# Two mixture-of-experts layers: direct f32 matmuls in place of three split passes

### Which function is being tuned?

```python
def _L2_ffn_ref(...):                       # l5: 8 experts, top 2, 352 wide
    ...
    for e in range(E):
        gate_up = x @ w_gate_up[e].T
        g, u = jnp.split(gate_up, 2, axis=1)
        inter = jax.nn.silu(g) * u
        out = out + inter @ w_down[e].T * comb[:, e:e + 1]

def _L3_ffn_ref(...):                       # l7: 64 routed experts, 128 wide; shared expert, 512 wide
    ...
    shared = jnp.einsum('ti,ih->th', relu2(jnp.einsum('th,hi->ti', x2d, w_up_shared)), w_down_shared)
    route_w = _route(x2d, gate_w, gate_bias)
    h = jnp.einsum('th,ehi->tei', x2d, w1_experts)
    a = relu2(h) * route_w[:, :, None].astype(x2d.dtype)
    routed = jnp.einsum('tei,eih->th', a, w2_experts)
    return (shared + routed).reshape(orig_shape)
```

### Which lines change?

The operands of `l5` and `l7` go to TensorE as plain f32, one matmul where there were three. The split buffers and the instructions that fill them are gone from all engines; GpSimd has no work left in the two layers. TensorE reads the weights where the loads put them, and in `l7` a ring slot is loaded again once the down products of its item are done. The four shared items of `l7` accumulate in four PSUM banks and are added to x once instead of four times; bank 4 + j now belongs to token pair j throughout. The quantized ctx, which `l5` wrote over the f32 activations `xnT`, has a buffer of its own.

```diff
+        k.wq_b = sb("wq_b", [P, NT * D], BF16)
...
# l5, TensorE
             def up(e, n):
-                pe.wait_ge(gu_lo_ready, e + 1)
...
-                    wait_slot(pe, prod_ready, q, 2)
+                    wait_slot(pe, inter_ready, q, 2)
                     for i in range(2):
                         for c in range(KC):
-                            for a, b in HI_LO:
-                                last = nc.tensor.matmul(bank[2 * (q % 2) + i][0:m, :], gu[a][:, e % 2, c, i * E_I + c0:i * E_I + c0 + m],
-                                                        xT[b][:, c, n * HALF:(n + 1) * HALF],
-                                                        start=(c == 0 and a == b), stop=(c == KC - 1 and a == 1))
+                            last = nc.tensor.matmul(bank[2 * (q % 2) + i][0:m, :], v["gu"][:, e, c, i * E_I + c0:i * E_I + c0 + m],
+                                                    k.xnT[:, c, n * HALF:(n + 1) * HALF], start=(c == 0), stop=(c == KC - 1))
...
                         for ci, (c0, m) in enumerate(E_CH):
-                            for a, b in HI_LO:
-                                last = nc.tensor.matmul(bank[4 + u % 4][:, i * D:(i + 1) * D],
-                                                        inter[a][0:m, (2 * e + n) % 3, ci, t * P:(t + 1) * P],
-                                                        dn[b][0:m, e % 2, ci, :], start=(ci == 0 and a == b), stop=(ci == 2 and a == 1))
+                            last = nc.tensor.matmul(bank[4 + u % 4][:, i * D:(i + 1) * D],
+                                                    inter[0:m, (2 * e + n) % 3, ci, t * P:(t + 1) * P],
+                                                    v["dn"][0:m, e, ci, :], start=(ci == 0), stop=(ci == 2))
...
# l5, VectorE
-            split_x_lo(k, s, xT, x_lo_ready)
...
-                    nc.vector.tensor_tensor(inter[0][0:m, slot % 3, ci, :], *args)
-                    nc.vector.tensor_tensor(prod[0:m, q % 2, :], *args).then_inc(prod_ready, 1)
+                    nc.vector.tensor_tensor(inter[0:m, slot % 3, ci, :], sg[0:m, q % 2, :], bank[2 * (q % 2) + 1][0:m, :],
+                                            ALU.mult).then_inc(inter_ready, 1)
...
# l5: ScalarE's gate_up_hi and down_hi, and the whole GpSimd block, are gone
...
# l7, SyncE
-                sp.wait_ge(w_lo_ready, i - R_RING + 1)
+                sp.wait_ge(down_full, 4 * (i - R_RING + 1))
...
# l7, TensorE
             def up(i):
-                pe.wait_ge(w_hi_ready, i + 1)
-                pe.wait_ge(w_lo_ready, i + 1)
+                pe.wait_ge(k.ring_here[i % R_RING], 16 * (i // R_RING + 1))
+                w = expert_raw(k, i)
...
-                        for a, b in HI_LO:
-                            last = nc.tensor.matmul(bank[g % 4][:], wt[a][:, i % R_SPLIT, c * R_I:(c + 1) * R_I],
-                                                    xT[b][:, c, n * HALF:(n + 1) * HALF],
-                                                    start=(c == 0 and a == b), stop=(c == KC - 1 and a == 1))
+                        last = nc.tensor.matmul(bank[g % 4][:], w[:, c * R_I:(c + 1) * R_I], k.xnT[:, c, n * HALF:(n + 1) * HALF],
+                                                start=(c == 0), stop=(c == KC - 1))
...
             def down(i):
...
-                        pe.wait_ge(a_lo_ready, 2 * i + j // 2 + 1)
-                    wait_slot(pe, down_used, u, 4)
+                        pe.wait_ge(a_ready, 2 * i + j // 2 + 1)
+                    if i > LAST_SH:
+                        pe.wait_ge(down_used, 4 * (i - R_SHC) + j + 1)
                     for m in range(2):
                         t = 2 * j + m
-                        for a, b in HI_LO:
-                            last = nc.tensor.matmul(bank[4 + u % 4][:, m * D:(m + 1) * D], aT[a][:, i % R_AHEAD, t * P:(t + 1) * P],
-                                                    wt[b][:, i % R_SPLIT, D:2 * D], start=(a == b), stop=(a == 1))
+                        if i > LAST_SH:
+                            first, end = True, True
+                        else:
+                            first, end = i == 0 and m == 0, i == LAST_SH
+                        last = nc.tensor.matmul(bank[4 + j][:, m * D:(m + 1) * D], aT[:, i % R_AHEAD, t * P:(t + 1) * P],
+                                                w[:, D:2 * D], start=first, stop=end, skip_group_check=i <= LAST_SH)
...
# l7, VectorE: split_x_lo and weights_hi are gone; ScalarE: one Square per half in place of two; GpSimd: nothing left
```

More of the change, by code:

```diff
@@ L17 @@
 BF16 = mybir.dt.bfloat16
-F32R = mybir.dt.float32r
 I32 = mybir.dt.int32
@@ L169 @@
 R_RING = 20
-R_SPLIT = 5
 R_AHEAD = 3
@@ L231, in ln_pe @@
     nc.tensor.wait_ge(s["xnT_ready"], NT)
[L239 to L261, removed]
 def start(k):
@@ L1638, in l5 @@
     s = ln_sems(k, "l5")
[L1639 to L1648, removed]
+    (gate_full, sub_ready, exp_ready, comb_ready, up_full, silu_ready, inter_ready, down_full, down_used, max_full, diag_ready,
+     scale_full, scale_ready) = (
+        k.sem(f"l5_{n}") for n in ("gate_full", "sub_ready", "exp_ready", "comb_ready", "up_full", "silu_ready", "inter_ready",
+                                   "down_full", "down_used", "max_full", "diag_ready", "scale_full", "scale_ready"))
+    inter = k.sb("l5_inter", [P, 3, 3, HALF])
+    sg = k.sb("l5_sg", [P, 2, HALF])
     small = k.sb("l5_small", [P, 5 * NT * E_E + 3 * NT])
@@ L1670, in up @@
             def up(e, n):
-                pe.wait_ge(gu_lo_ready, e + 1)
                 for ci, (c0, m) in enumerate(E_CH):
                     q = UPS * e + 3 * n + ci
-                    wait_slot(pe, prod_ready, q, 2)
+                    wait_slot(pe, inter_ready, q, 2)
                     for i in range(2):
                         for c in range(KC):
-                            for a, b in HI_LO:
-                                last = nc.tensor.matmul(bank[2 * (q % 2) + i][0:m, :], gu[a][:, e % 2, c, i * E_I + c0:i * E_I + c0 + m],
-                                                        xT[b][:, c, n * HALF:(n + 1) * HALF],
-                                                        start=(c == 0 and a == b), stop=(c == KC - 1 and a == 1))
+                            last = nc.tensor.matmul(bank[2 * (q % 2) + i][0:m, :], v["gu"][:, e, c, i * E_I + c0:i * E_I + c0 + m],
+                                                    k.xnT[:, c, n * HALF:(n + 1) * HALF], start=(c == 0), stop=(c == KC - 1))
                         last.then_inc(up_full, 1)
             def down(e, n):
-                pe.wait_ge(dn_lo_ready, e + 1)
                 pe.wait_ge(inter_ready, UPS * e + 3 * (n + 1))
@@ L1700, in _ @@
             pe.wait_ge(scale_ready, 1)
-            pe.wait_ge(x_lo_ready, NT)
             up(0, 0)
@@ L1732, in intermediate @@
                     dve.wait_ge(up_full, 2 * q + 2)
-                    wait_slot(dve, inter_ready, q, 2)
                     if slot >= 3:
                         dve.wait_ge(down_full, 2 * (slot - 2))
-                    args = sg[0:m, q % 2, :], bank[2 * (q % 2) + 1][0:m, :], ALU.mult
-                    nc.vector.tensor_tensor(inter[0][0:m, slot % 3, ci, :], *args)
-                    nc.vector.tensor_tensor(prod[0:m, q % 2, :], *args).then_inc(prod_ready, 1)
+                    nc.vector.tensor_tensor(inter[0:m, slot % 3, ci, :], sg[0:m, q % 2, :], bank[2 * (q % 2) + 1][0:m, :],
+                                            ALU.mult).then_inc(inter_ready, 1)
             shape = [P, NT, E_E]
@@ L1770, in _ @@
                 if u % 4 == 0 and 1 <= e <= QUANTIZE_STEPS:
-                    quantize(k, e - 1, flat(k.ctx), k.w_scale[:], flat(k.ctx), flat(k.xn), quantized_ctx(k))
+                    quantize(k, e - 1, flat(k.ctx), k.w_scale[:], flat(k.ctx), flat(k.xn), k.wq_b[:])
         @block.scalar
         def _(act):
[L1776 to L1784, removed]
             wait_weights(act, k, "l5")
[L1787 to L1790, removed]
+            ln_act(k, s)
             act.wait_ge(sub_ready, 1)
@@ L1795, in _ @@
                 act.wait_ge(up_full, 2 * q + 1)
-                wait_slot(act, prod_ready, q, 2)
+                wait_slot(act, inter_ready, q, 2)
                 nc.scalar.activation(sg[0:m, q % 2, :], bank[2 * (q % 2)][0:m, :], ACT.Silu).then_inc(silu_ready, 1)
[L1798 to L1836, removed]
 QUANTIZE_STEPS = 5
@@ L1864, in l6 @@
     scaled, magic = area(k.SC, 0, 2048), area(k.SC, 2048, 2048)
-    wq_b = quantized_ctx(k).rearrange("p (t d) -> p t d", d=D)
+    wq_b = k.wq_b[:].rearrange("p (t d) -> p t d", d=D)
     xq_b = area(k.SC, 5120, 1024).bitcast(BF16).rearrange("p (t d) -> p t d", d=D)
@@ L1959, in l7 @@
     s = ln_sems(k, "l7")
[L1960 to L1967, removed]
+    (gate_full, sig_ready, up_full, relu_used, a_ready, down_full, down_used) = (
+        k.sem(f"l7_{n}") for n in ("gate_full", "sig_ready", "up_full", "relu_used", "a_ready", "down_full", "down_used"))
```

(78 more changed lines are left out.)

### Where does the old version spend its time?

How to read it: one execution, slowest core, us unless ns; L and a number is a source line. 1 busy time by engine, 2 the same in 40 slices (tenths; PEclk the granted TensorE clock), 3 DMA queues, 4 the chain that set the end, 5 groups by cost and what they waited for, 6 DMA issues and landing times. The chain is left out here.

```text
span 2140.9 us, 25113 instructions
## 1 busy us (share of the span) xinstructions
PE 1745.9 (82%) x9243; PEld 1348.5 (63%) x9243; DVE 1434.4 (67%) x2505; ACT 954.0 (45%) x1527; POOL 810.7 (38%) x473
## 2 busy tenths in 40 slices
PE   6996989999987456856477687984999669999998
PEld 3664646666643446755466635663888549999998
DVE  3555657767612999999999625567445586666666
ACT  2432145555435366565566412222221145666564
POOL 3710000000003758646676122101554127666765
PEclk8996999999989678878788888995999869999999
DMA  3003100000010000000000040000000201111000
GB/s 113 1 1 133 35 12 1 0 1 1 0 60 0 0 1 1 1 1 1 1 1 1 1 187 1 1 0 0 1 1 1 101 21 55 45 50 45 26 1 21
DMA packets 16186, 49.28 MB, mean 23 GB/s; under 512 B 3640, under 2 KB 4544, under 8 KB 14016
## 3 DMA queue, kind: packets, MB, share of 16 engines
q1 hardware_dynamic: 16064, 47.68, 6.3%
HBM read 46.62 MB, written 1.05 MB: 22 GB/s over the span
## 5 line engine op out<-in xcount | busy, mean ns | idle before, releaser
L1277 POOL TENSOR_TENSOR WB_sb<-SC_sb 128x2025 f32<-128x2025 f32 x36 | 191.9, 5359 | 611.4 <-ACT SC_sb L1298 560.8
L2083 DVE SCALAR_TENSOR_TENSOR x_sb<-bank,SC_late_sb,x_sb 128x256 f32<-128x256 f32 x512 | 206.3, 476 | 128.8 <-PE bank L2014 128.8
L2119 POOL TENSOR_TENSOR l_a_lo_sb<-SC_late_sb,l_a_hi_sb 128x512 fp32r<-128x512 f32 x136 | 177.3, 1306 | 64.1 <-ACT SC_late_sb L2104 64.1
L1192 PE MATMUL bank<-ident_sb,WB_sb 128*128 128x128 f32 (+1 forms) x1152 | 142.0, 288 | 38.3 <-ACT WB_sb L1325 38.3
L1192 PEld LDWEIGHTS bank<-ident_sb,WB_sb 128*128 128x128 f32 (+1 forms) x1152 | 140.2, 203 | 40.3 <-ACT WB_sb L1325 40.1
L2014 PE MATMUL bank<-l_w_hi_sb,l_a_hi_sb 128*128 128x256 f32 x544 | 153.7, 282 | 1.1 <-DVE x_sb L2078 1.1
L2014 PE MATMUL bank<-l_w_hi_sb,l_a_lo_sb 128*128 128x256 f32 x544 | 153.9, 283 | 0.0
L2014 PE MATMUL bank<-l_w_lo_sb,l_a_hi_sb 128*128 128x256 f32 x544 | 153.9, 283 | 0.0
L1277 POOL TENSOR_TENSOR SC_sb<-SC_sb 128x2025 f32<-128x2025 f32 x21 | 114.0, 5449 | 82.3 <-PE bank L1192 82.3
L2099 ACT ACTIVATE SC_late_sb<-bank 128x512 f32<-128x512 f32 x136 | 80.2, 590 | 143.1 <-PE bank L2000 143.1
L1261 DVE SCALAR_TENSOR_TENSOR WB_sb<-WB_sb,l_thr_sb,WA_sb 128x2025 f32<-128x2025 f32 x36 | 130.9, 3637 | 9.7 <-ACT WA_sb L1319 9.7
(11 more groups left out here) (387 smaller groups left out, 4547.7 us busy)
## 6 DMA issues: line engine op xcount, KB each, us to landing
WA_late_sb<-experts SPq DMA_DIRECT2D x68, 256.0 KB, 2.7
WB_sb<-l_gu SPq DMA_DIRECT2D x1, 5632.0 KB, 20.3
WB_sb<-l_dn SPq DMA_DIRECT2D x1, 3072.0 KB, 27.1
ctx_sb<-ctx SPq DMA_DIRECT2D x2, 1024.0 KB, 4.9
WB_sb<-l_w SPq DMA_DIRECT2D x2, 1024.0 KB
WA_sb<-l_wq SPq DMA_DIRECT2D x1, 2048.0 KB, 12.0
WA_sb<-l_wo SPq DMA_DIRECT2D x1, 2048.0 KB, 17.9
WB_sb<-l_up_e SPq DMA_DIRECT2D x1, 2048.0 KB, 9.8
```

What stands on the lines that cost most here:

```text
L1192: last = nc.tensor.matmul(bank[c // 4][0:m, (c % 4) * P:(c % 4 + 1) * P], ut[i % NS][:, c * P:c * P + m], k.ident[:], start=(h == 0 and c ...
L1277: nc.gpsimd.tensor_tensor(ut[i % NS].rearrange("p (a b) -> p a b", b=K_NK), sim[:, t, h, :].unsqueeze(2).to_broadcast([P, K_NK, K_NK]), si ...
L2083: last = nc.vector.scalar_tensor_tensor(k.x[:, t, :], src[:, m * D:(m + 1) * D], route[:, t, i - R_SHC:i - R_SHC + 1], k.x[:, t, :], ALU.m ...
L2119: nc.gpsimd.tensor_tensor(aT[1][:, i % R_AHEAD, ts], sq[:, g % 4, :], aT[0][:, i % R_AHEAD, ts].bitcast(F32), ALU.subtract).then_inc(a_lo_ ...
```

### How long did it take before?

| what | value |
|---|---|
| median of the runs | 2143.19 us |
| the profiled execution's own span | 2140.9 us |
| PE busy | 1745.9 us (82%), 9243 matmul records |
| PEld busy | 1348.5 us (63%) |
| VectorE (DVE) busy | 1434.4 us (67%) |
| ScalarE (ACT) busy | 954.0 us (45%) |
| GpSimd (POOL) busy | 810.7 us (38%) |
| mean granted TensorE clock | 0.889 |

### Faster or slower?

The edit cost 5.6% of the run time.

The changed kernel took 2263.27 us (median of four runs, 2262.49 to 2263.82) against 2142.57 us before (four runs; the kernel before was run again beside the experiments, where its median is 2142.05): a ratio of 1.0563, 95% interval 1.0548 to 1.0578, or 120.7 us more. The profiled execution's span is 2261.7 us, against 2140.9 us before.

A forecast was written before the change was run, and what follows sets the result against it. The prediction took TensorE, busy without a gap at a granted clock of 1.00, to bound the fifth and seventh layers. Its terms summed as 2143 + 90 + 45 - 6 = 2272 us; it predicted 2273 us, range 2254 to 2294.

The forecast's parts named there:

- The main cause: Matmuls of the fifth and seventh layers: one f32 matmul of 512 columns takes 0.86 us, three split ones 0.69 us.
- The term of `l5`: Fifth layer: TensorE time of its matmuls goes from 203 to 248 us, 45 us more.
- The term of `l7`: Seventh layer: an expert's matmuls go from 5.58 to 6.9 us, 90 us more over 68 experts.
- The price after: Seventh layer: one expert after the change, 4 matmuls of 0.86 and 8 of 0.43 us, takes 6.9 us.
- The heads: Heads, where TensorE is busy 5.27 of 30 us: removed work may gain time there, 6 us in all.
- That the removed work is worth little beside a saturated TensorE: Both layers: copies, subtractions and 16 additions removed from VectorE, ScalarE and GpSimd are worth little beside a saturated TensorE.
- The prediction's way to a faster kernel: Both layers: if an f32 matmul's two records overlapped, it would cost 0.43 or 0.22 us, time near 1950 us; faster 0.02.
- The sum: Whole kernel: 2143 us before, plus 90 and 45 us for the two layers, minus 6 us for the heads, 2272 us.

### Why was the prediction right, and where its terms were off?

**The main cause: one f32 matmul occupies TensorE longer than the three split (float32r) ones that it replaces.** It was forecast at 0.86 us against 0.69 us for 512 columns, from the distance between starts in rows of the kernel before, and that is what happened: one of the 68 expert items of `l7` went from 5.63 to 6.88 us. With the form of the matmuls changed alone, and all the splitting work of the other engines kept, the kernel took 2271.18 us against 2142.05 us before. From its first up product to its last down product TensorE was busy without a gap in both layers (but for one wait of 1.1 us in `l7` before), so its extra time went straight into the end: 45.33 + 84.35 = 129.7 us in the two layers. The granted clock was 1.00 there before and after, apart from the first 3 to 5 us of each.

The Trainium skill, "FP8 and Floating Point Precision", section "TensorE Precision Notes", counts four passes through the array for true FP32. The trace agrees in kind: 0.86 us for 512 columns is 3.7 times the 0.23 us of a split pass. Taken alone, four passes for three would be an estimate of 4/3; the two layers' stretches of up and down products grew by (249.6 + 469.4) / (204.3 + 385.1) = 1.22, so the measurement decides for the distances between starts. Why a split pass takes a little more than a quarter of an f32 matmul was not tried.

**The term of `l5` (45 us, from 203 to 248 us)** was right: 204.3 to 249.6 us, 45.3 us more. The few microseconds at a granted clock of 0.50 at its start, 5.0 before and 3.8 after, were in neither figure and nearly cancel. With `l5` changed alone the kernel took 2182.00 us, 40 us above before: this term and the shorter head.

**The term of `l7` (90 us) was mis-sized: it measured 84.3 us.** The prediction took 5.58 us for the 36 matmuls of an item before, from 645 matmul records in a window of 100 us. Records that only reach into a window count whole there, and 100 us do not hold long and short matmuls in the proportion of an item. The distance between like starts gives 5.63 us, hence (6.88 - 5.63) x 68 = 85 us. The price after, 6.9 us, was right; rounding it up from 6.88 makes 1.4 us of the 90. A window of the kernel before that is as long as one item shows the first of the two errors:

```profile
1900.00:1905.62 5.62, 5.62 (x38) 5.13 (x37) 3.56 (x9) 3.39 (x7) 3.89 (x4) 1.00 0.17 47
```

It holds 38 matmul records where an item has 36: two reach in over its start. In the 100 us, an item every 5.63 us would give 639 records; of the 6 too many, two reach in and the rest is the proportion.

**The heads (6 us gained)**, the stretches of the two layers ahead of their first up products, were right in sum, 5.6 us in `l5` and at most 1.2 us ahead of `l7`, but the reason given, fewer copies and subtractions, was only part. VectorE's eight layernorm operations took 6.46 us before and 2.67 us after, and the variance operation ahead of them 1.01 against 0.17 us, because GpSimd no longer works beside them: together 4.6 of the 5.6 us. Three GpSimd subtractions put back into the changed kernel's head made the eight take 10.81 us and the head 7.6 us longer.

**That the removed work is worth little beside a saturated TensorE** held. GpSimd lost 367 us of work, ScalarE 85 and VectorE 60; the kernel with the direct matmuls was only 7.9 us faster without that work than with it, most of it in the heads. The shared experts' accumulation in PSUM, put alone into the kernel before, gave a ratio of 0.9993 (0.9983 to 1.0002), and 1.3 us in its layer; it saves 12 additions and not the 16 that the prediction counts, since four remain.

**The prediction's way to a faster kernel** was that the two records in which the trace shows each f32 matmul overlap, so that a matmul costs one record's step, 0.43 us. It did not happen: the four up products of an item, eight records, took 3.43 us, so each matmul cost two steps, 0.86 us.

The sum, 2272 us, came out 9 us too high (the forecast itself says 2273, and no term stands for the 1 us): 90 for 84.3 is most of it. Another 1.6 us lie before the two layers, in code that the change leaves alone; that stretch ends between 1462.1 and 1464.7 us in the six profiled executions, with no order by kernel, so it is taken for variation.

### What carries over to other kernels?

Where TensorE is saturated, price a change of its operand type by the distance between starts of like matmuls in the same trace, at the same granted clock, and not by the number of instructions: a third of the matmuls was 22% more TensorE time here. Work that was removed from engines beside the saturated one gave back little but what it had held up at the edges of a stage. And when the cost of a repeated item is read, measure from a start to the same start of the next item; a count in a window was 0.9% low, which over 68 items was 3.4 us.

### What did the runs show of the hardware that was not expected?

A VectorE operation that meets a running GpSimd instruction can be held for the whole of it. A 128x256 f32 operation with per-partition scalars, 0.40 us by itself, took up to 3.24 us beside GpSimd subtractions of 3.15 to 3.20 us; while they followed one another, one operation passed per GpSimd instruction. The Trainium skill, "SBUF — State Buffer", section "SBUF: two separate sides", describes the port pair that the two engines share as "an exclusive lock, not a bandwidth split", and the trace agrees.

Not every VectorE operation is held. The additions of `l7`, which read PSUM, took 476 ns each beside a busy GpSimd and 479 ns without it. The eight statistics operations of the layernorm in `l5` took 2.71 us before, where GpSimd's first subtraction ran beside the last of them, and 2.71 us after. TensorE showed no effect either: its 1,088 down records were busy 245.6 us with GpSimd working beside them and 245.6 us without.
